# Softmax column sums split between DMA, GpSimd and TensorE, with maxima and shifts computed further ahead

### What is the reference?

```python
q = einsum('oc,bcn->bon', Wq, xf) + bq     # 8 channels
k = einsum('oc,bcn->bon', Wk, xf) + bk     # 8 channels
v = einsum('oc,bcn->bon', Wv, xf) + bv     # 64 channels
att = softmax(einsum('bcn,bcm->bnm', q, k), axis=-1)
out = gamma[0] * einsum('bcm,bnm->bcn', v, att) + x
```

### Which lines change?

Of each chunk's 25 key blocks, six are now summed by DMA. Pairs of neighbouring blocks are moved into a two-block accumulator `sum_dma`: blocks 4 and 5 by a copy from SyncE's queue, blocks 8 and 9 and then 13 and 14 by transfers that add, issued by GpSimd behind its sixth and tenth add. GpSimd itself adds the fourteen blocks 0 to 3, 6, 7, 10 to 12 and 15 to 19, in thirteen adds instead of fifteen. TensorE's z task sums eight sources: GpSimd's accumulator, the two of `sum_dma` and blocks 20 to 24. The accumulator `sum_dma` takes space that `weighted` had. The maxima run 53 tiles ahead instead of 46, and each shift task comes 24 or 25 steps before the chunk that uses it (before: 16 to 22); its splitting steps on GpSimd, and some others there, are placed behind other adds.

```diff
-LEAD = 46
+LEAD = 53
-PE_FIRST = 16
-POOL_BLOCKS = list(range(PE_FIRST))
+PE_FIRST = 20
+DMA_PAIRS = [(4, 5), (8, 9), (13, 14)]
+DMA_BLOCKS = [b for pair in DMA_PAIRS for b in pair]
+DMA_BEHIND = {5: 1, 9: 2}
+DMA_ADDS = len(DMA_PAIRS) - 1
+COPY_STEP = 7
+POOL_BLOCKS = [b for b in range(PE_FIRST) if b not in DMA_BLOCKS]
-X2_BEHIND = [(0, 10, 0, 4), (1, 10, 4, 7)]
+X2_BEHIND = [(0, 10, 0, 4), (1, 12, 4, 7)]
-SHIFT_STEPS = [-16, 7, 33, 53, 83, 108, 133]
+SHIFT_STEPS = [-24, 1, 26, 51, 76, 101, 126]
-UNIT_BEHIND = [(1, 2, 5, 9), (1, 3, 5, 9)]
-SHIFT_BEHIND = [(1, 6, 5, 8), (0, 0, 4, 7), (0, 1, 5, 8), (0, 2, 2, 5), (0, 3, 5, 8), (0, 4, 5, 8), (0, 5, 5, 8)]
+UNIT_BEHIND = [(1, 2, 4, 7), (1, 3, 4, 7)]
+SHIFT_BEHIND = [(1, 6, 2, 5)] + [(0, c, 2, 5) for c in range(CHUNKS - 1)]
...
-        weighted = sums[:, 0, 0, 0:CW]
+        sum_dma = sums[:, 0]
+        weighted = sb("weighted", [128, CW])[:, :]
...
+        def pair_of(n):
+            first, second = DMA_PAIRS[n]
+            return probs[:, first:second + 1:second - first, :, :].rearrange("p s b n -> p s (b n)")
...
+            def copy_pair(p, c):
+                if c > 0 or not is_first(p):
+                    sp.wait_ge(z_ready, at(p, CHUNKS, c))
+                sp.wait_ge(exp_done, at(p, STEPS, c * BLOCKS + DMA_PAIRS[0][-1] + 1))
+                sp.dma_start(sum_dma, pair_of(0)).then_inc(dma_copied, 16)
...
                 for s in steps_of(prep):
+                    if s < STEPS and s % BLOCKS == COPY_STEP:
+                        copy_pair(p, s // BLOCKS)
...
                         nc.gpsimd.tensor_tensor(acc, sl[0] if n == 0 else acc, sl[-1], ALU.add).then_inc(pool_added, 1)
+                        if n in DMA_BEHIND:
+                            k = DMA_BEHIND[n]
+                            pool.wait_ge(dma_copied, at(p, 16 * CHUNKS, 16 * (c + 1)))
+                            if k > 1 or c > 0 or not is_first(p):
+                                pool.wait_ge(dma_added, at(p, 16 * CHUNKS * DMA_ADDS, 16 * (c * DMA_ADDS + k - 1)))
+                            pool.wait_ge(exp_done, at(p, STEPS, c * BLOCKS + DMA_PAIRS[k][-1] + 1))
+                            nc.gpsimd.dma_start(sum_dma, pair_of(k), accum_op=ALU.add).then_inc(dma_added, 16)
...
-                    added = [sum_pool[:, a]]
+                    pe.wait_ge(dma_added, at(p, 16 * CHUNKS * DMA_ADDS, 16 * (n + 1) * DMA_ADDS))
+                    added = [sum_pool[:, a], sum_dma[:, 0], sum_dma[:, 1]]
...
+                    elif j in DMA_PAIRS[0]:
+                        act.wait_ge(dma_copied, at(p, 16 * CHUNKS, 16 * c))
+                    elif j in DMA_BLOCKS:
+                        n = [n for n, o in enumerate(DMA_PAIRS) if j in o][0]
+                        act.wait_ge(dma_added, at(p, 16 * CHUNKS * DMA_ADDS, 16 * ((c - 1) * DMA_ADDS + n)))
```

More of the change, by code:

```diff
@@ L282, in build @@
         pool_added = sem("pool_added")
+        dma_copied = sem("dma_copied")
+        dma_added = sem("dma_added")
         z_out = sem("z_out")
@@ L1091, in _ @@
                 reduce_tile(first, m)
-                if m == SHIFT_LAST[0] + 1:
-                    negate(first, 0)
+                for c in range(CHUNKS):
+                    if m == SHIFT_LAST[c] + 1:
+                        negate(first, c)
             drive(dve, body)
```

### What does the profiler show before the change?

One profiled execution on the slowest core, in us unless ns is written; L12 is line 12 of the kernel. 1 busy time (PEld: TensorE's weight loads), 2 busy tenths in 40 slices (PEclk: granted clock), 3 DMA queues, 4 the chain that ended last, 5 costly groups with the idle time before them and its releaser, 6 DMA issues.

```text
span 4387.3 us, 167119 instructions
## 1 busy us (share of the span) xinstructions
PE 4222.9 (96%) x74728; PEld 2600.9 (59%) x74728; DVE 3748.0 (85%) x3800; ACT 3141.3 (72%) x3914; POOL 3753.2 (86%) x2016
## 2 busy tenths in 40 slices
PE   7795999999999999999999999999999999999998
PEld 5562566666666565666666565666666566666655
DVE  3566899999989898998989898998989898998993
ACT  8882777777777776777777777777777677777675
POOL 0002999999999998999999999999999999999997
PEclk9995999999999999999999999999999999999999
DMA  9661111111120111111120111111120111111000
GB/s 272 164 188 24 37 32 41 29 38 32 27 46 16 42 30 39 31 38 33 25 48 16 41 31 42 29 38 32 26 47 16 41 29 41 32 31 32 16 18 20
DMA packets 172736, 198.48 MB, mean 45 GB/s; under 512 B 95120, under 2 KB 157680, under 8 KB 169840
## 3 DMA queue, kind: packets, MB, share of 16 engines
q1 hardware_dynamic: 167696, 163.69, 15.5%
q0 software_dynamic: 4320, 24.09, 3.2%
HBM read 110.64 MB, written 49.99 MB: 37 GB/s over the span
## 4 chain that ended last, share of the span: by engine, by line
PE 81%; DMA 6%; DVE 5%; ACT 5%; SPq 1%; issue 1%; POOL 1%; POOLq 0%; ACTq 0%; DVEq 0%
PE bank L751 43%; PE ring L729 12%; PE ring L714 11%; PE ring L701 10%; DVE maxes L1028 4%; PE ring L683 2%; DMA xbuf<-in_x 2%; DMA qk<-shift_rows 2%; DMA shift_rows<-shift 1%; ACT sums L808 1%; ACT qk L808 1%; ACT values L808 1%; DMA inverse_rows<-z_sum 1%; PE ring L622 1%; PE ring L689 1%
## 5 line engine op out<-in xcount | busy, mean ns | idle before, releaser
L589 POOL TENSOR_TENSOR sums<-sums,big 128x896 f32<-128x896 f32 x1568 | 3338.7, 2129 | 100.8
L1028 DVE TENSOR_REDUCE maxes<-ring 128x2 f32<-128x896 f32 x2800 | 3040.3, 1091 | 400.0 <-PE ring L714 300.7
L751 PE MATMUL bank<-big,values 64*64 64x224 f32 (+1 forms) x43904 | 3052.6, 353 | 17.5 <-DVE sums L1050 17.5
L923 ACT ACTIVATE big<-ring 128x896 f32<-128x896 f32 (+1 forms) x2800 | 2557.9, 915 | 545.6 <-PE ring L729 520.1
L751 PEld LDWEIGHTS bank<-big,values 64*64 64x64 f32 x43904 | 1571.2, 133 | 596.1 <-DVE sums L1050 43.5
L714 PE MATMUL ring<-qk 48*64 48x448 bf16 x11200 | 1021.7, 355 | 39.5 <-DMA qk<-part_rows 25.8
L729 PE MATMUL ring<-qk 51*64 51x448 bf16 x11200 | 1025.1, 356 | 23.7 <-DMA qk<-shift_rows 14.7
L729 PEld LDWEIGHTS ring<-qk 51*64 51x64 bf16 x11200 | 321.7, 103 | 430.1 <-issue 120.0
L714 PEld LDWEIGHTS ring<-qk 48*64 48x64 bf16 x11200 | 323.1, 105 | 248.9 <-DVE maxes L1028 42.2
L701 PE MATMUL ring<-big,ones 128*32 128x448 f32 x4032 | 445.6, 543 | 0.0
L907 ACT ACTIVATE big<-ring 128x448 f32<-128x448 f32 x112 | 60.8, 543 | 454.5 <-PE ring L701 454.5
(11 more groups left out here) (88 smaller groups left out, 1495.7 us busy)
## 6 DMA issues: line engine op xcount, KB each, us to landing
xbuf<-in_x SPq DMA_DIRECT2D x17, 1568.0 KB, 10.6
big<-inverse_rows SPq DMA_DIRECT2D x224, 112.0 KB, 3.0
out<-xbuf SPq DMA_DIRECT2D x112, 224.0 KB, 2.0
xbuf<-in_x POOLq DMA_DIRECT2D x15, 896.0 KB, 8.2
conv_rows<-big SPq DMA_DIRECT2D x16, 784.0 KB, 5.6
big<-conv_rows SPq DMA_DIRECT2D x15, 784.0 KB, 4.4
xbuf<-in_x POOLq DMA_DIRECT2D x15, 672.0 KB, 6.9
qk<-part_rows SPq DMA_DIRECT2D x96, 98.0 KB
```

The costliest lines, as they stand in the source:

```text
L589: nc.gpsimd.tensor_tensor(acc, sl[0] if n == 0 else acc, sl[-1], ALU.add).then_inc(pool_added, 1)
L751: m = nc.tensor.matmul(banks[h][CH * b:CH * b + CH, cols], v[parity(p)][keys, j, CH * b:CH * b + CH], probs[keys, j, b, cols], start=(j == ...
L923: nc.scalar.activation(slot(j, rows), ring[slot_of("score", p, s)][0:rows, :, 0:CW], ACT.Exp).then_inc(exp_done, 1)
L1028: nc.vector.tensor_reduce(maxes[0:rows, :, j, c], ring[slot][0:rows, :, 0:CW], AX, ALU.max).then_inc(reduced, 1)
```

### How long did it take before?

| what | value |
|---|---|
| time, median of 3 runs | 4376.54 us (4373.65 to 4380.9) |
| the profiled execution's own time | 4389.22 us |
| its span in the trace | 4387.3 us |
| granted TensorE clock, mean | 0.983 |
| busy: TensorE, VectorE, ScalarE, GpSimd | 96%, 85%, 72%, 86% |
| one maximum (VectorE, 128x896) | 1091 ns, 2800 of them |
| one add of a block (GpSimd, 128x896) | 2129 ns, 1568 of them |
| share of the chain that ended last: PE, DMA, DVE, ACT | 81%, 6%, 5%, 5% |
| DMA queues' packets: SyncE's queue, GpSimd's queue | 15.5%, 3.2% of 16 engines' span |

### What did the forecast say?

TensorE was taken to set the pace. 112 chunks times 0.78 plus about 0.2 us save 110 us; seven more maximum tiles cost 8 us, partly returned at the end: 4278 us stated, range 4250 to 4365.

### What happened to the run time?

The kernel now needs 1.7% less time.

The changed kernel takes 4304.31 us (median of four runs, 4302.57 to 4305.91) where the kernel before, timed beside it, took 4377.39 us (4373.65 to 4380.9): a ratio of 0.9828, with a 95% interval of 0.9815 to 0.984. That is 73 us less, inside the range that was forecast; the likeliest case, 4278 us, was 26 us too low.

The account below looks back on a forecast made before the run.

Parts of the forecast that it names:

- the likeliest case: Time of the whole changed kernel: 4278 us, with faster at 0.76, same at 0.08 and slower at 0.16.
- TensorE sets the pace, and two sources fewer in its z task give 0.78 us per chunk: TensorE's column sums Z, once per chunk: ten sources take 3.89 us, about 0.39 each; eight save 0.78 us.
- VectorE's scale and store of a finished chunk, which run beside the z task, would eat the gain, were they not relieved: Beside Z: unchanged VectorE would lengthen TensorE's wait; GpSimd idling for block 6 lets VectorE end over 1 us earlier.
- yardstick, 0.61 us: Time of a VectorE operation less disturbed by GpSimd, of like size to the 2.41 us one beside Z.
- A further 0.2 us per chunk from the wait behind the z task: Score matmuls behind Z: their 0.32 us wait for a maximum should mostly go, about 0.2 us per chunk.
- the slow case, 4680 us: Adding transfers take 12 us instead of 8.2; Z waits about 3.5 us per chunk, GpSimd stalls; slower had chance 0.16.
- GpSimd has room, and the adding transfers land in time: Per chunk GpSimd drops two 2.13 us adds, issues two 0.89 us transfers; the second lands some 4 us before Z.
- Seven more tiles of maxima ahead cost 8 us at the start, partly returned at the end: Kernel's start: seven more maximum tiles run ahead, costing 8 us, partly returned at the kernel's end.

### Why was the prediction right, and where it was off?

The main cause of the measured gain of 73 us is TensorE's shorter z task, which sums the denominators: 0.75 us less in each of 112 chunks, 84 us. It counts only because the same change clears VectorE's way beside it.

**TensorE sets the pace, and two sources fewer in its z task give 0.78 us per chunk: right, a little less.** The task went from 3.89 to 3.14 us, and a chunk without other disturbances from 34.67 to 33.92 us: 0.75 us both. With the z task alone made ten sources long again, the changed kernel took 4384.13 us instead of 4304.31, a ratio of 0.9999 (0.9989 to 1.0008) to the kernel before.

**VectorE's scale and store of a finished chunk, which run beside the z task, would eat the gain, were they not relieved: right.** With the z task of the kernel before cut to eight sources (three blocks of keys left out, a constant in place of one) and nothing else changed, the time stayed at 4376 us (ratio 0.9988), and the score matmuls behind the z task waited 0.85 us for a maximum. With all of the change but other blocks given to the DMA, so that GpSimd had adds to do beside the store, the store took 2.79 us instead of 0.73 and the kernel 4367.5 us. So GpSimd's idle 2.35 us, which look like waste, are what the gain passes through. The kernel before shows the same store both ways: beside GpSimd's adds it took 2.4 us, and once, in the last chunk, when GpSimd had no adds left, 0.68 us:

```profile
4384.22 0.68 DVE L1060 SCALAR_TENSOR_TENSOR xbuf<-sums,small,xbuf 128x448 f32<-128x448 f32 x1
```

The forecast took its yardstick, 0.61 us, from another operation. That one ran beside an add of GpSimd's all the same, but one of its two inputs is in PSUM (`bank`); its size came close. The Trainium skill has the mechanism, in "SBUF — State Buffer", under "Who interferes with whom": a VectorE instruction with two SBUF inputs contends with a GpSimd instruction that reads SBUF, since its second input comes through the read interface that both share. The traces agree: the store, with its two inputs in SBUF, took 0.68 to 0.73 us where GpSimd had no adds to do and 2.4 to 2.8 us beside them.

**A further 0.2 us per chunk from the wait behind the z task: wrong.** This is the term that was mis-sized: it put down 22 us for a wait of the score matmuls for a maximum, and the time shows next to none of it. The 0.32 us wait was read from a pair's fifth chunk. In the kernel before, such waits of 0.2 us and more shortly behind the z task stand in a pair's fourth and fifth chunk alone, 18.3 us in fourteen pairs; that is 0.19 us per chunk in the mean, so the size of the wait was nearly right. But its going freed next to nothing. The largest, 0.73 us in each fourth chunk, is there in the changed kernel too, as a wait for ScalarE instead of VectorE, and each fifth chunk has a new wait for a maximum later on, 0.54 us in the mean. Over 3000 us all waits of the score matmuls for a maximum went only from 55.3 to 48.2 us, and an undisturbed chunk gained 0.75 us and no more.

**The sum.** 4377 us less 110 and plus 8 is 4275 us, and a return at the end would lower it further, so the forecast 4278 us does not quite follow from its own terms. The price of the slow case, 4680 us, counts the z task's 87 us as gained (4377 - 87 + 112 times 3.5), although its text calls them lost.

**GpSimd has room, and the adding transfers land in time: right.** GpSimd's busy share fell from 86% to 80%. The transfers landed after 7.4 us (8.2 forecast), the second of a chunk 4.8 us ahead of the next z task in the median of fourteen pairs and never less than 2.9 us there (4 forecast). The z tasks waited 1.1 us for them in all, so the forecast way to a slower kernel, adding transfers of 12 us, did not come about.

**Seven more tiles of maxima ahead cost 8 us at the start, partly returned at the end: right in kind at the start, the return not shown.** The stretch from the first tile to the first exponential grew by 5.5 us, from 50.7 to 56.2; with lead and shift steps put back it was 50.8. The last pair lost 6.3 us, little more than the 5.6 us of a mean pair. What follows its last exponential lost 6.9 us, but with the lead put back that stretch was as short (25.4 us), so the lead is not what shortened it; what did stays open.

**What the prediction left out: the transfers' effect on the small ones.** It counted the longer lead as a cost only and gave the earlier shifts no term. With both put back as they were, GpSimd's part of the shift placed to fit and all else as changed, the kernel takes 4574.5 us, 4.2% more than the kernel before: the small transfers that carry Z, its inverse and the shift hold SyncE for 3.3 to 3.4 us per hop instead of 1.2 to 1.7, and TensorE waits for shift rows, 177.5 us in 3000 us. So the danger was rightly looked for at the DMA, but in the wrong transfers, and the longer lead with the earlier shifts, put back only together, is what averts it. "DMA: Bandwidth & Descriptors" of the Trainium skill says, under "Issuing engines are not separate DMA queues", that transfers issued by SyncE and GpSimd run on the same 16 engines and interleave. These hop times agree with it: the inverse's hop through SyncE's queue took 1.4 us with no bulk packets in flight and 3.7 us with them, mostly GpSimd's adding transfers.

A part of the slowed hops remains in the changed kernel. Its waits from 520 to 4200 us have these lines:

```profile
POOL sums L622 <- DMA sums<-big: 26.1, 14, 3.7
DVE z_sum L1080 <- DMA z_in<-z_rows: 6.4, 7, 1.6
```

All of them stand in a pair's fifth chunk. There the copy and the Z rows are issued behind the fourteen transfers that bring the next pair's `qk`, and GpSimd or VectorE waits for them. In the mean of fourteen pairs this chunk gained only 0.13 us instead of 0.75. The fourth gained 0.44 us, for another reason: the shift task, moved away from its ninth step, freed only 0.14 us there instead of some 0.4 as in most others, since another task stands on that step. Against that, the first two chunks gained 1.74 and 1.13 us, the excess of 1.4 us lying at their last steps, where the kernel before waited for shift rows. That these nearly cancel, with the start and the end, is what the run with ten sources shows; how much each is worth alone was not run.

### What carries over to other kernels?

When work comes off the bounding engine, look at what the others do in its shadow: the engine that was just in time becomes the new wait, and the gain is only real if that one gets faster too. Where an operation of VectorE has both inputs in SBUF and runs beside GpSimd's adds, as the store does here, the place of GpSimd's idle time can matter more than its amount. Bulk transfers that are themselves in time can still delay the small transfers of a serial chain, so such chains need their start moved earlier along with them.

### What did the runs show of the hardware that was not expected?

A wait of a few microseconds can cost TensorE more than its length. In the kernel before, late shift rows held it for 3.8 us in one chunk:

```profile
1683.17 0.56 SPq L454 DMA_DIRECT2D qk<-shift_rows  x2
1684.95 0.14 PEld L729 LDWEIGHTS ring<-qk 51*64 51x64 bf16 x4 [3.80 <-DMA qk<-shift_rows]
1684.96 0.59 PE L729 MATMUL ring<-qk 51*64 51x448 bf16 x4 [3.40 <-DMA qk<-shift_rows]
```

The windows around it (length; busy time of PE, PEld, DVE, ACT and POOL; then the granted clock, DMA share and GB/s):

```profile
1681.00:1685.00 4.00, 0.60 (x16) 0.19 (x12) 1.27 (x2) 0.57 (x1) 2.69 (x2) 0.97 0.42 85
1685.00:1688.20 3.20, 3.20 (x36) 1.95 (x40) 1.09 (x1) 1.28 (x2) 0.00 (x0) 0.51 0.00 0
1688.20:1700.00 11.80, 11.80 (x208) 6.48 (x204) 10.96 (x10) 6.49 (x8) 10.79 (x5) 1.00 0.06 22
```

Behind the wait the granted clock was 0.51, the lower of its two levels (1.2 GHz), for 3.2 us; a group of score matmuls took 0.59 us instead of 0.36. From the scores before the wait to the third scores behind it 8.5 us passed, where three undisturbed steps of 1.14 us take 3.4: the wait of 3.8 us cost 5.1 us. With the shifts put back in the changed kernel the granted clock was 0.98 in the mean from 1000 to 4000 us, where the changed kernel itself had 1.00.
